# Class-token products from fp16 high and low parts, with their weights streamed through two staging buffers

## What was changed

The class products go over to fp16 high and low parts. The ten weight arrays (five of 768 KB, five of 576 KB) are loaded one after another into two staging buffers `wst`, all ten twice: first VectorE finds the largest magnitude of each, two behind each of the steps 1 to 5, from which powers of two for scaling are made behind steps 6 and 7; then ScalarE writes the scaled fp16 high parts and VectorE the low parts, two arrays behind each of the steps 8 to 12. The SyncE queue issues each load once the buffer is free again. `class_hidden` (five fp16 products in place of two fp32 ones) moves to steps 11 and 12, and its gelus are split into high and low parts one atom at a time through one buffer `gc32`. `class_outputs` has the gelus stationary and the weights moving, three products of 192 columns for each of the six chunks of an atom, behind steps 14 and 15, so that rows of candidates come out and the transposes back are gone; some of the rows are moved to other partitions by six small DMAs. The class output is stored behind step 17, before behind step 12.

```diff
-        acp = sb("acp", [PC, NC, 2, D + 1], F32, bctx)
-        ain2_sb = sb("ain2_sb", [DH, NATOM, HID], F32, bctx)
+        ain_hi = sb("ain_hi", [128, 2, NATOM, HID], F16, bctx)
+        ain_lo = sb("ain_lo", [128, 2, NATOM, HID], F16, bctx)
+        aout_hi = sb("aout_hi", [128, NATOM, KH, D], F16, bctx)
+        aout_lo = sb("aout_lo", [128, NATOM, KH, D], F16, bctx)
...
+        gc32 = sb("gc32", [128, KH, 3, NB], F32, bctx)
...
+        wst = sb("wst", [128, 2, 2 * HID], F32, ectx)
...
+        def staged(k):
+
+            return wst[:, k % 2, 0:2 * HID if k % 10 < NATOM else KH * D]
+
+        def split_weights(k):
+
+            a = k % 10
+            if a < NATOM:
+                return (staged(k).rearrange("p (c h) -> p c h", c=2), ain_hi[:, :, a, :], ain_lo[:, :, a, :], 0)
+            a -= NATOM
+            return staged(k).rearrange("p (q d) -> p q d", q=KH), aout_hi[:, a], aout_lo[:, a], 2
...
-            def load_aout(a):
-                eng.dma_start(aout_sb[:, a], aout[:, a]).then_inc(ld_aout, 16)
-
-            def load_ain1(a, b):
-                eng.dma_start(ain1_sb[:, a:b, :], ain1[:, a:b, :]).then_inc(ld_ain[0], 16)
-
             def load_class_biases():
-                for dst, src in ((abin_sb[:, :, :], abin), (about1_sb[:, :], about1), (about2_sb[:, :], about2)):
-                    eng.dma_start(dst, src).then_inc(ld_ain[0], 16)
-
-            mid_slot = {-3: load_rest_c, 3: lambda: load_weights(0), 5: lambda: load_weights(1), 23: load_class_biases,
-                        24: lambda: load_ain1(0, 1), 25: lambda: load_ain1(1, 2), 26: lambda: load_ain1(2, 4),
-                        27: lambda: load_ain1(4, 5)}
+                eng.dma_start(abin_sb[:, :, :], abin).then_inc(ld_abin, 16)
+
+            mid_slot = {-3: load_rest_c, 3: lambda: load_weights(0), 5: lambda: load_weights(1), 23: load_class_biases}
             mid_slot.update({4 * k - 6: lambda k=k: load_text(k) for k in range(1, NB // 4)})
-            mid_slot.update({29 + a: lambda a=a: load_aout(a) for a in range(3)})
...
-            def load_more():
-                eng.dma_start(ain2_sb[:, 2:NATOM, :], ain2[:, 2:NATOM, :]).then_inc(ld_ain[2], 16)
+                for k in range(2):
+                    load_stage(k)
+
+            def load_stage(k):
+                if k >= 4 * NATOM:
+                    return
+                if 2 <= k < 12:
+                    eng.wait_ge(cw_peak, k - 1)
+                elif k >= 12:
+                    eng.wait_ge(cw_low, k - 11)
+                a = k % 10
+                src = ain[a] if a < NATOM else aout[a - NATOM]
+                eng.dma_start(staged(k), src).then_inc(ld_wst[k % 2], 16)
...
-            schedule(slot, step, {0: load_classes, 1: load_more, 2: load_rows_c, 3: lambda: load_aout(3),
-                                  4: lambda: load_aout(4), 12: class_out})
+            def load_more_and_rows_c():
+                load_rows_c()
+                load_stages(4, 6)
+
+            def load_biases():
+                eng.wait_ge(cw_low, 4 * NATOM - 10)
+                eng.dma_start(biases[:, :, :, :], about).then_inc(ld_biases, 16)
+
+            def move_cand():
+                eng.wait_ge(k_moved, 2)
+                for j in range(2):
+                    for k in range(3):
+                        eng.dma_start(cand[NB * k:NB * k + NB, j, :], cand0[NB * j:NB * j + NB, k, :]).then_inc(ld_cand, 16)
+
+            schedule(slot, step, {0: load_classes, 1: lambda: load_stages(2, 4), 2: load_more_and_rows_c,
+                                  3: lambda: load_stages(6, 8), 4: lambda: load_stages(8, 10),
+                                  5: lambda: load_stages(10, 12), 8: lambda: load_stages(12, 14),
+                                  9: lambda: load_stages(14, 16), 10: lambda: load_stages(16, 18),
+                                  11: lambda: load_stages(18, 20), 12: load_biases, 15: move_cand, 17: class_out})
...
             def turn_classes():
...
+                eng.wait_ge(k_vhi, 1)
+                eng.wait_ge(k_vlo, 2)
                 eng.wait_ge(p_exp, 2 * NB)
+                out = ps_ct[:, 0:288].bitcast(F16).rearrange("p (k n) -> p k n", k=3)
                 for j in range(2):
-                    w = slice(96 * j, 96 * j + 96)
-                    eng.transpose(ps_ct[0:DH, w], xcls[:, j, 0:DH], ident32[0:96, 0:96])
-                    mm = eng.transpose(ps_ct[0:DH, 192 + 96 * j:288 + 96 * j], xcls[:, j, DH:D],
-                                       ident32[0:96, 0:96])
+                    for k in range(3):
+                        mm = eng.transpose(out[:, k, 96 * j:96 * j + 96], vcls[:, j, 128 * k:128 * k + 128],
+                                           ident[0:96, 0:96])
                 mm.then_inc(k_turned, 1)
 
+            def turn_class_peaks():
+                eng.wait_ge(cw_max, 3)
+                eng.wait_ge(k_xct, 1)
+                eng.transpose(ps_ct[0:3, 0:128], cpeak[:, :], ident32[:, :]).then_inc(cw_turned, 1)
+
+            def spread_class_peaks():
+                eng.wait_ge(cw_diag, 1)
+                eng.matmul(ps_ct[:, 128:131], ones[:, :], diag[:, :], start=True, stop=True).then_inc(cw_peaks, 1)
+
             def class_hidden(first, last):
 
                 if first == 0:
-                    eng.wait_ge(k_xct, 2)
-                    eng.wait_ge(ld_ain[0], 16 * 7)
-                    eng.wait_ge(ld_ain[1], 16)
-                if first == 2:
-                    eng.wait_ge(ld_ain[2], 16)
+                    eng.wait_ge(k_xct, 1)
+                    eng.wait_ge(cw_kept, 1)
+                    eng.wait_ge(cw_high, NATOM)
+                    eng.wait_ge(cw_low, NATOM)
                 for a in range(first, last):
-                    n0, dn, n, _ = atom_tokens(a)
+                    n = atom_tokens(a)[2]
+                    t = slice(a, a + 4, 3) if a < 3 else slice(3 * (a - 3), 3 * (a - 2))
                     for q in range(KH):
                         u = 2 * a + q // 3
                         if q % 3 == 0 and u >= 2:
                             eng.wait_ge(k_gelu, 3 * (u - 1))
                         out = ps_ch[u % 2][:, 96 * (q % 3):96 * (q % 3) + NB * n]
                         w = slice(128 * q, 128 * q + 128)
-                        eng.matmul(out, ain1_sb[:, a, w], xct1[:, n0:n0 + dn * (n - 1) + 1:dn, :],
-                                   start=True, stop=False)
-                        mm = eng.matmul(out, ain2_sb[:, a, w], xct2[:, n0:n0 + dn * (n - 1) + 1:dn, :],
-                                        start=False, stop=True)
+                        eng.matmul(out, ain_hi[:, 0, a, w], xct[:, 0, t, :], start=True, stop=False)
+                        eng.matmul(out, ain_hi[:, 0, a, w], xct[:, 2, t, :], start=False, stop=False)
+                        eng.matmul(out, ain_lo[:, 0, a, w], xct[:, 0, t, :], start=False, stop=False)
+                        eng.matmul(out, ain_hi[:, 1, a, w], xct[:, 1, t, :], start=False, stop=False)
+                        mm = eng.matmul(out, ain_lo[:, 1, a, w], xct[:, 1, t, :], start=False, stop=True)
                         if q % 3 == 2:
                             mm.then_inc(k_hid, 1)
 
-            def class_outputs(half):
-
-                if half == 0:
-                    eng.wait_ge(k_gelu, NATOM * KH)
-                    eng.wait_ge(ld_aout, 16 * NATOM)
-                else:
-                    eng.wait_ge(k_biased, NATOM)
-                m, d0 = DH, (DH, 0)[half]
-                out = ps_ct[0:m, 0:384].rearrange("p (r n b) -> p r n b", r=2, n=NCLS)
-                for a in range(NATOM):
-                    n0, dn, n, r = atom_tokens(a)
-                    for q in range(KH):
-                        mm = eng.matmul(out[:, 1 - r, n0:n0 + dn * (n - 1) + 1:dn, :],
-                                        aout_sb[:, a, q, d0:d0 + m],
-                                        gt[:, q, 1 - r, n0:n0 + dn * (n - 1) + 1:dn, :],
-                                        start=(q == 0), stop=(q == KH - 1))
-                    mm.then_inc(k_cand, 1)
-
-            def class_back(j):
-
-                if j:
+            def class_outputs(a):
+
+                r, at = (1, 2 * a) if a < 3 else (0, 4 * (a - 3))
+                if a == 3:
+                    eng.wait_ge(k_pad, 4)
+                    eng.wait_ge(k_ghi, NATOM)
+                    eng.wait_ge(k_glo, classes_before(NATOM))
+                    eng.wait_ge(cw_low, 2 * NATOM)
+                if a == 2:
                     eng.wait_ge(k_out, 2)
-                else:
-                    eng.wait_ge(k_biased, 2 * NATOM)
-                for r in range(2):
-                    out = ps_ct[0:96, D * r:D * r + D]
-                    eng.transpose(out[:, 0:DH], cand1[:, r, 3 * j:3 * j + 3, :], ident32[0:DH, 0:DH])
-                    mm = eng.transpose(out[:, DH:D], cand2[:, r, 3 * j:3 * j + 3, :], ident32[0:DH, 0:DH])
-                mm.then_inc(k_back, 1)
```

(231 more changed lines are left out.)

52 lines of the change are left out of this document (28 added, 24 removed).

## What the kernel has to compute

```python
patch_out = gelu(patch_tokens @ fc1_w.T + fc1_b) @ fc2_w.T + fc2_b
hid_all = gelu(einsum('bnd,ahd->bnah', cls_tokens, atom_in_w) + atom_in_b)      # 5 atoms, 192 -> 768
sh_pair = hid_all[:, arange(6)[:, None], src, :]                               # 2 atoms per token
route_candidates = einsum('bnrh,nrdh->bnrd', sh_pair, atom_out_w[dst]) + atom_out_b[dst]   # 768 -> 192
cls_out = chosen_candidate * chosen_probability
h = h + concatenate([cls_out, patch_out])
```

## Baseline

| what | value |
| --- | --- |
| median of 3 runs | 433.78 us (432.84 to 434.74) |
| the profiled execution's own time | 433.18 us |
| its span, first to last instruction | 431.4 us |
| TensorE matmul busy | 416.9 us (97%) |
| weight loads busy | 346.5 us (80%) |
| VectorE busy | 294.7 us (68%) |
| ScalarE busy | 249.0 us (58%) |
| GpSimd busy | 172.0 us (40%) |
| chain of work that ended last, TensorE's share | 89% |
| 5 loads of `aout_sb` of 576 KB, issue to landing | 4.9 us (median) |
| 15 stores of `out_ab` | 384 KB each |
| granted TensorE clock, mean | 0.992 |
| granted TensorE clock, 237.7 to 241.3 us | 0.53 |

### Profiler output for the unedited kernel

One profiled execution on the slowest core, in us unless ns is written; L12 is line 12 of the kernel. 1 busy time (PEld: TensorE's weight loads), 2 busy tenths in 40 slices (PEclk: granted clock), 3 DMA queues, 4 the chain that ended last, 5 costly groups with the idle time before them and its releaser, 6 DMA issues.

```text
span 431.4 us, 9573 instructions
## 1 busy us (share of the span) xinstructions
PE 416.9 (97%) x3526; PEld 346.5 (80%) x3526; DVE 294.7 (68%) x860; ACT 249.0 (58%) x498; POOL 172.0 (40%) x258
## 2 busy tenths in 40 slices
PE   7986999999999999999999999999999999999996
PEld 6976999989999999855669597697777766667786
DVE  0556789889898888745888356576388777666553
ACT  1243544466555654679765747737466777666662
POOL 2345533345666466730255042242235433444100
PEclk9999899999999999999999899999999999999999
DMA  7998699868999965866675240330521233332111
GB/s 215 238 236 184 148 250 224 189 163 179 192 195 208 199 174 116 157 189 136 155 90 153 39 129 2 74 74 0 74 58 39 53 74 74 87 74 64 44 32 59
DMA packets 80145, 54.40 MB, mean 126 GB/s; under 512 B 64355, under 2 KB 70348, under 8 KB 80003
## 3 DMA queue, kind: packets, MB, share of 16 engines
q1 hardware_dynamic: 80099, 53.80, 55.6%
HBM read 30.66 MB, written 7.94 MB: 89 GB/s over the span
## 4 chain that ended last, share of the span: by engine, by line
PE 89%; DMA 3%; ACT 2%; issue 2%; SPq 2%; DVE 1%; POOL 0%; DVEq 0%; ACTq 0%
PE bank L541 21%; PE bank L765 8%; PE bank L767 8%; PE bank L766 8%; PE bank L741 5%; PE bank L743 5%; PE bank L742 5%; PE bank L744 5%; PE bank L745 5%; PE bank L599 3%; PE bank L602 3%; PE bank L823 2%; DMA xt<-v 2%; PE bank L601 2%; PE bank L806 2%
## 5 line engine op out<-in xcount | busy, mean ns | idle before, releaser
L1389 DVE SCALAR_TENSOR_TENSOR glo<-g,up,ghi 128x512 f16<-128x512 f32 (+2 forms) x108 | 82.3, 768 | 65.8 <-ACT ghi L955 65.7
L946 ACT ACTIVATE g<-bank,b_sb,down 128x512 f32<-128x512 f32 (+2 forms) x108 | 81.0, 753 | 45.7 <-PE bank L745 45.6
L765 PE MATMUL bank<-w2hi,ghi 128*128 128x192 f16 (+2 forms) x414 | 101.9, 246 | 0.0
L766 PE MATMUL bank<-w2lo,ghi 128*128 128x192 f16 (+2 forms) x414 | 101.8, 246 | 0.0
L767 PE MATMUL bank<-w2hi,glo 128*128 128x192 f16 (+2 forms) x414 | 101.8, 246 | 0.0
L955 ACT ACTIVATE ghi<-g,up 128x512 f16<-128x512 f32 (+2 forms) x108 | 75.0, 699 | 0.0
L541 PE MATMUL bank<-wtok_sb,xa_sb 128*128 128x192 f32 x384 | 69.3, 331 | 1.4 <-DMA xa_sb<-in_xa 1.4
L541 PEld LDWEIGHTS bank<-wtok_sb,xa_sb 128*128 128x128 f32 x384 | 61.9, 191 | 1.8 <-DMA xa_sb<-in_xa 1.7
L1093 POOL TENSOR_TENSOR v<-x,v 128x512 f16<-128x512 f32 (+2 forms) x18 | 20.6, 1143 | 91.7 <-ACT v L918 91.7
L1078 POOL TENSOR_TENSOR v<-x,v 128x384 f16<-128x384 f32 x32 | 29.2, 912 | 57.0 <-ACT v L891 57.0
L599 PE MATMUL bank<-v,pp 128*128 128x193 f16 x160 | 37.3, 249 | 6.2 <-issue 4.6
(11 more groups left out here) (186 smaller groups left out, 857.0 us busy)
## 6 DMA issues: line engine op xcount, KB each, us to landing
xa_sb<-in_xa SPq DMA_DIRECT2D x32, 384.0 KB, 3.6
xb_sb<-in_xb SPq DMA_DIRECT2D x16, 384.0 KB, 5.1
out_ab<-h SPq DMA_DIRECT2D x15, 384.0 KB
aout_sb<-in_aout SPq DMA_DIRECT2D x5, 576.0 KB, 4.9
h<-in_txtb SPq DMA_DIRECT2D x16, 90.0 KB, 4.1
xt<-v SPq DMA_TRANSPOSE x82, 3.7
ain_sb<-in_ain SPq DMA_DIRECT2D x2, 576.0 KB, 5.4
ain_sb<-in_ain SPq DMA_DIRECT2D x3, 288.0 KB, 3.3
```

What stands on the lines that cost most here:

```text
L765: eng.matmul(out, hi, w2hi[:, q, :], start=(q == 0), stop=False)
L766: eng.matmul(out, hi, w2lo[:, q, :], start=False, stop=False)
L946: eng.activation(g32[:, u % 4, 0:N], ps_f1[u % 4][:, 0:N], ACT.Gelu, bias=b1_sb[:, q:q + 1], scale=down[:, 0:1]).then_inc(gelu_done, 1)
L1389: eng.scalar_tensor_tensor(glo[:, s % 2, q, 0:N], g32[:, u % 4, 0:N], up[:, 3:4], ghi[:, s % 2, q, 0:N], ALU.mult, ALU.subtract).then_inc( ...
```

## A guess before measuring

The prediction took TensorE to bound the feed-forward steps, busy throughout a 12.3 us step. About 11 us gained on TensorE minus 8 us of waiting left about 3 us gained: 430.5 us, range 423 to 440 us.

## Timing with the edit

Slower: a run takes 2.6% more time than it did.

The changed kernel took 442.97 us (median of 6 runs, 441.73 to 445.35) where the kernel before took 432.67 us in the same comparison: a ratio of 1.0256, with a 95% interval of 1.0221 to 1.0291. It is slower by about 10 us. One run of a later kernel (448.92 us, class gelus' low parts put first) fell in a slower state of the chip and is left out of that kernel's figures.

What follows compares the result with a forecast made beforehand.

Steps and rivals of the forecast that it cites:

- TensorE gains 11 us: Class products on TensorE: 24.5 us of fp32 products and transposes removed, fp16 products and transposes added, about 11 us gained.
- "stand close to TensorE's step": Feed-forward steps: two arrays behind a step add about 3.3 us to ScalarE or VectorE, from 9.8 and 6.7 us.
- 3 us of waiting for transposes behind the staged loads: SyncE queue: staged loads, up to 1.5 MB a step, issued late by the row transposes' queue, cost 3 us in all.
- 5 us of waiting where ScalarE and VectorE split the class gelus in turns through one buffer: Behind steps 11 and 12: gelu, high part and low part alternate one atom at a time, 5 us of TensorE waiting.
- The small moves and the later class store hidden behind the last steps: End of the kernel: the small moves and later class store were claimed hidden behind the last steps.
- The way to the other side: Steps 8 to 12: VectorE and ScalarE behind, transposes late; 16 us come back, 439 us; slower by over 0.5%: 0.32.

## Review

### Why the prediction was wrong

It forecast 430.5 us and faster; the change measured 442.97 us and slower. TensorE did have 11.2 us less work, but 14.9 us more waiting, and the clock took about 4.6 us on top. The main cause is VectorE's load. The change puts 33 us of staging work on VectorE (10 maxima of 1.3 to 1.7 us, 10 low parts of 1.4 us and more), two arrays a step in ten steps, and VectorE had no room for them: in the changed kernel it is busy 14.72 of 15.26 us and 13.28 of 14.11 us in the steps 9 and 10, and 93% or more of every step from 3 to 10 (89% of step 2). Its backlog makes TensorE wait, directly for gelus and through the queue for row transposes (the DMA transposes that bring a step's rows to its first layer). A second cause hid behind it: the loads into the staging buffers, and loads of partial sums of the attention in packets of 1,544 bytes, lie ahead of the row transposes in one queue. With VectorE's part of the staging cut to 192 columns of each array the kernel took 437.99 us, with the loads put behind the transposes 442.19 us, and with both 426.02 us, 1.3% below the kernel before (without most of that work of VectorE's, so not a kernel to use). So either cause alone is enough to lose the gain: VectorE's full work costs 16 us where the loads are out of the way, the loads' place 12 us where VectorE has room.

- TensorE gains 11 us, from fp16 products 0.03 and 0.08 us apart in place of fp32 ones: right. The class products went from 24.6 to about 13 us.
- ScalarE and VectorE "stand close to TensorE's step" with two arrays more: this step failed, on VectorE's side. VectorE was read as 6.7 us from one window of 12.3 us that left out the class block behind that step. It varies from step to step: 9.67 us in that whole step of 17.51 us, then 6.59, 10.61 and 9.37 us in the next three, of 12.4 to 12.8 us each. Summed over the steps 1 to 12 it was busy 118.5 us in the kernel before and 157.2 us in the changed one, 33 us of the difference being the staging. TensorE's own work for twelve steps is now about 154 us (12 bare steps of 12.41 us and 5.1 us of hidden class products), so VectorE is over it and not close to it. For ScalarE the step held: it had 8.6 us in a step like 9 or 10 and takes 2.5 to 3.1 us more, and with its part cut to 192 columns the kernel gained nothing (445.17 us).
- 3 us of waiting for transposes behind the staged loads: under-sized, it was 9.6 us. The loads did slow the landing (ahead of step 3 it came 8.9 us after issue behind full loads, 3.8 us behind small ones), but with all staged loads but the first two made small the kernel still took 442.79 us, since transposes were issued as late and VectorE's backlog stayed.
- 5 us of waiting where ScalarE and VectorE split the class gelus in turns through one buffer: 4.9 us, right in size, and its reason mostly holds: with VectorE's staging shortened 3.6 us of it stayed. Its longest wait, 3.1 us, had another: two low parts of weights ran on VectorE until 350.2 us, ahead of the gelu's. With that order reversed the waits were 5.6 us.
- The small moves and the later class store hidden behind the last steps: right. From the start of step 16 to the end it was 24.5 us, and 24.3 us before.
- Stretches in which TensorE's granted clock was at 0.50 in or behind the waits cost about 4.6 us more than before; they were not in the sum.
- The way to the other side was named (VectorE and ScalarE behind in the steps 8 to 12, the transposes late in most of nine steps, 439 us), with a chance of 0.32. VectorE was full from step 2 on and not from step 8, TensorE waited for the transposes of five steps, and the clock came on top.

Another thing had gone with the fp32 blocks: slack. In the kernel before, 5 us of class products stood behind each of the steps 3, 4, 6 and 7, and its transposes landed 6 to 17 us before they were needed in the steps 4 to 12; in the changed kernel those of steps 2, 3, 4, 6, 7 and 10 ended a wait or landed at the very moment. That the blocks gave VectorE, ScalarE and the queue this lead is argued from the traces; no run took them out alone.

The Trainium skill, on its page "VectorE: DVE Perf Modes", section "The TRN2 errata — SBUF-src ops pay a fixed extra latency per instruction", has an fp32 addition of two tensors at (N + 151) / 0.96 ns, which gives an estimate of 1.76 us for 1,536 elements. For the low parts, another operation on two tensors, the trace agrees in part: two of 1,536 in a row took 3.53 us, the next two 4.43 us. The Trainium skill, on "DMA: Bandwidth & Descriptors", section "Queues, rings and completion order", says that each DMA engine takes the descriptors of one ring in order. The trace agrees in that transposes issued behind two staged loads landed 7.7 us after issue, and 4.1 us without loads.

Open: some 1.7 of the 10 us are not assigned. Maxima and low parts were shortened together, so what the first stream of the weights (the maxima) costs by itself was not measured. The staged loads and the loads of partial sums were not parted either with VectorE's work shortened; there 6.2 of the 7.9 us of waiting for transposes lay ahead of step 4, behind both.

### What to carry to other kernels

Work taken from the engine that bounds a kernel is worth what the next engine has room for: take that engine's busy time over several whole steps, with everything that hangs on them (here 118.5 us in twelve steps), and add the new work before the gain is counted. When a wait names a DMA, ask what the DMA's issue waited for; moving the DMA up in its queue only moves the wait if the engine behind it is full. Where two causes each suffice for a loss, taking away either one shows little (0.8 us for the loads' place and 5 us for VectorE's staging here), and only both together show the gain (17 us).

### What the runs showed of the hardware

In the changed kernel TensorE's granted clock was 1.00 (2.4 GHz) for 1.2 us after a wait of 2.7 us and then 0.50 (1.2 GHz) for 3.4 us; in another wait of 2.7 us it fell to 0.50 after 2.2 us, for 3.4 us; in a wait of 3.1 us it fell after 2.1 us and stayed there for 6.8 us. No fall came with a wait of 2.6 us, at 220.7 us. In the kernel before it was at half for 3.4 us at 237.6 us, right behind class products and without a wait; no run here explains that one.

Transposes behind loads land at very different times in executions that are alike up to there: ahead of step 4 they were issued at 230.1 us and landed at 238.8 us in the changed kernel, and at 230.3 and 243.3 us in the kernel that differs only behind the steps 11 and 12, where it has VectorE's low parts of the class gelus ahead of those of the weights.
